# Cross-attention kernel: first-stage values three pairs behind, more buffers, moved tiles, earlier block output

### What does this kernel compute?

```python
# L0: x_c = x, x_s = ctx, both (64, 64, 256) = (batch, channel, time)
Mn = conv1x1(Wn, bn, inorm(x_c)); Mm = conv1x1(Wm, bm, inorm(x_s))
A  = softmax(einsum('bct,bcs->bts', Mn, Mm))
Ml = conv1x1(Wl, bl, x_s)
x  = conv1x1(Wo, bo, einsum('bcs,bts->bct', Ml, A)) + x_c
# L1: D 256, 16 heads of 128, 64 query rows and 64 + 1 keys per batch (the last is a bias key)
for i in (1, 2):
    h = layer_norm(x)
    x = x + softmax(q(h) @ k(ctx).T) @ v(ctx) @ wo + bo      # cross-attention i
x = x + gelu(layer_norm(x) @ w_fc1 + b_fc1) @ w_fc2 + b_fc2  # F 1024
```

### What does the change do?

In the first stage the values are multiplied three pairs behind the logits, `z_pt` gets a second buffer and `z_v` a third, and VectorE adds EPS in place of GpSimd. Block 0's statistics, normalisation and turn stand two or three pairs later. `z_x` and `z_w` lie in the space of the `v` weights. `wo` begins 128 bytes past a multiple of 2048, the context tiles 352 bytes past one; the MLP's `g` tiles begin 224 bytes past. The constants and small tiles, `q_sb`, `k_sb`, `v_sb` and `s_sb` also have other addresses. In the slots, `x_out` stands ahead of VectorE's wait for the exponential.

```diff
+W_OFF, OFF = 128, 224
...
     for n in "qkvo":
-        w_hi[n], w_at[n] = sp.put("w_hi_" + n, [P, GROUPS, PIECE], F32R)
-        w_lo[n], lo_at = sp.put("w_lo_" + n, [P, GROUPS, PIECE], F32R)
+        hi_at, lo_at = sp.at, sp.at + WEIGHT
+        if n == "o":
+            hi_at, lo_at = hi_at + W_OFF, lo_at + W_OFF
+        w_at[n] = hi_at
...
-    cx_hi, _ = sp.put("cx_hi", [P, 2, HG * P], F32R)
-    cx_lo, _ = sp.put("cx_lo", [P, 2, HG * P], F32R)
+    cx_at = sp.at + W_OFF + OFF
+    cx_hi, _ = sp.put("cx_hi", [P, 2, HG * P], F32R, cx_at)
+    cx_lo, _ = sp.put("cx_lo", [P, 2, HG * P], F32R, cx_at + PART)
...
-    z_w, _ = zs.put("z_w", [P, 4, P])
-    z_x, _ = zs.put("z_x", [P, ZX, D])
+    z_w, _ = zs.put("z_w", [P, 4, P], F32, w_at["v"] + 3 * PIECE * 4)
+    z_x, _ = zs.put("z_x", [P, ZX, D], F32, w_at["v"] + PIECE * 4)
...
-    z_pt, _ = zs.put("z_pt", [P, 2, 2, D])
-    z_v, _ = zs.put("z_v", [P, 2, 2, P])
+    z_pt, _ = zs.put("z_pt", [P, 2, 2, 2, D])
+    z_v, _ = zs.put("z_v", [P, 3, 2, P])
...
-    g_hi, _ = sp.put("g_hi", [P, FT, TOK], F32R, w_at["k"])
+    g_hi, _ = sp.put("g_hi", [P, FT, TOK], F32R, w_at["k"] + OFF)
...
 # GpSimd, z_normalise
-                e.wait_ge(S.z_mvd, i + 1)
-                e.tensor_scalar(z_rs[:, par, :], z_mv[:, par, :, 1], EPS, None, ALU.add).then_inc(S.z_eps, 1)
                 e.wait_ge(S.z_eps, i + 1)
...
-                if i == 21:
+                if i == 23:
                     rstd_of(0)
...
 # ScalarE, z_ptev and z_evac_v
-                ge(e, S.z_pv, i)
+                ge(e, S.z_pv, i - 1)
...
-                ge(e, S.z_pv, i - 1)
+                ge(e, S.z_pv, i - 2)
...
 # VectorE, z_stats
+                e.wait_ge(S.z_mvd, i + 1)
+                e.tensor_scalar(z_rs[:, par, :], z_mv[:, par, :, 1], EPS, None, ALU.add).then_inc(S.z_eps, 1)
...
-                if 13 <= i < 13 + PAIRS:
-                    first_stats(i - 13)
+                if 16 <= i < 16 + PAIRS:
+                    first_stats(i - 16)
...
-                if i > 1:
-                    z_final(i - 2)
+                if i > 2:
+                    z_final(i - 3)
...
 # VectorE, super_slot
                                 four(mx).unsqueeze(3).to_broadcast([P, 2, HG, KEYS]), ALU.subtract).then_inc(S.sub_done, 1)
+                if u == 1 and g > 0:
+                    x_out(g - 1)
                 e.wait_ge(S.exp_done, U + 1)
...
-                if u == 1 and g > 0:
-                    x_out(g - 1)
...
 # TensorE
-                if i > 1:
-                    z_values(i - 2, 0)
+                if i > 2:
+                    z_values(i - 3, 0)
                 z_logits(i)
-                if i > 1:
-                    z_values(i - 2, 1)
+                if i > 2:
+                    z_values(i - 3, 1)
```

More of the change, by code:

```diff
@@ L137, in build @@
     sp = Space(nc, base)
+    rows_sb, _ = sp.put("rows_sb", [P, K])
+    prm, _ = sp.put("prm", [P, 2, PRM])
+    small, _ = sp.put("small", [P, 3, 2 * HG])
+    mx, sm, rc = small[:, 0, :], small[:, 1, :], small[:, 2, :]
+    st6, _ = sp.put("st6", [P, PAIRS, 6])
+    mv, _ = sp.put("mv", [P, PAIRS, 2])
+    rstd, _ = sp.put("rstd", [P, PAIRS])
+    mhalf, _ = sp.put("mhalf", [P, PAIRS])
     w_hi, w_lo, w_raw, w_at = {}, {}, {}, {}
     PIECE = DC * HG * K
+    WEIGHT = GROUPS * PIECE * 4
+    sp.at = (sp.at + 2047) // 2048 * 2048
     for n in "qkvo":
-        w_hi[n], w_at[n] = sp.put("w_hi_" + n, [P, GROUPS, PIECE], F32R)
-        w_lo[n], lo_at = sp.put("w_lo_" + n, [P, GROUPS, PIECE], F32R)
-        w_raw[n], _ = sp.put("w_raw_" + n, [P, GROUPS, PIECE], F32, lo_at)
[L145 to L148, removed]
-    cx_hi, _ = sp.put("cx_hi", [P, 2, HG * P], F32R)
-    cx_lo, _ = sp.put("cx_lo", [P, 2, HG * P], F32R)
-    shared_end = sp.at
+        hi_at, lo_at = sp.at, sp.at + WEIGHT
+        if n == "o":
+            hi_at, lo_at = hi_at + W_OFF, lo_at + W_OFF
+        w_at[n] = hi_at
+        w_hi[n], _ = sp.put("w_hi_" + n, [P, GROUPS, PIECE], F32R, hi_at)
+        w_lo[n], _ = sp.put("w_lo_" + n, [P, GROUPS, PIECE], F32R, lo_at)
+        w_raw[n], _ = sp.put("w_raw_" + n, [P, GROUPS, PIECE], F32, lo_at)
+        sp.at = lo_at + WEIGHT
+        if n == "o":
+            ident, _ = sp.put("ident", [P, P])
+            lmat, _ = sp.put("lmat", [P, H, H + 1])
+            pb_sb, _ = sp.put("pb_sb", [P, PAIRS, H + 1])
+            sp.at = (sp.at + 2047) // 2048 * 2048
     h_hi, _ = sp.put("h_hi", [P, DC, TOK], F32R)
@@ L163, in build @@
     pt_sb, _ = sp.put("pt_sb", [P, 2 * HG, Q])
-    ident, _ = sp.put("ident", [P, P])
-    rows_sb, _ = sp.put("rows_sb", [P, K])
+    q_sb, shared_at = sp.put("q_sb", [P, 6, TOK])
+    v_sb, _ = sp.put("v_sb", [P, PAIRS, HG * K])
+    PART = 2 * HG * P * 4
+    cx_at = sp.at + W_OFF + OFF
+    cx_hi, _ = sp.put("cx_hi", [P, 2, HG * P], F32R, cx_at)
+    cx_lo, _ = sp.put("cx_lo", [P, 2, HG * P], F32R, cx_at + PART)
+    sp.at = cx_at + 2 * PART
+    k_sb, _ = sp.put("k_sb", [P, HG, 2 * PAIRS, KEYS])
+    s_sb, _ = sp.put("s_sb", [P, 2 * HG, KEYS])
     pbt_sb, _ = sp.put("pbt_sb", [P, TOK], F32R)
@@ L168, in build @@
     bw_f, _ = sp.put("bw_f", [H + 1, D])
[L169 to L177, removed]
+    shared_end = sp.at - 4096
     assert sp.at <= nc.sbuf_usable_end, (sp.at, nc.sbuf_usable_end)
@@ L209, in build @@
     assert zs.at <= shared_end
-    g_hi, _ = sp.put("g_hi", [P, FT, TOK], F32R, w_at["k"])
[L212 to L217, removed]
+    g_hi, _ = sp.put("g_hi", [P, FT, TOK], F32R, w_at["k"] + OFF)
+    g_lo, _ = sp.put("g_lo", [P, FT, TOK], F32R, w_at["k"] + 16384 + OFF)
+    g_raw, _ = sp.put("g_raw", [P, 4, TOK], F32, w_at["v"] + 2048)
+    b2_bc, _ = sp.put("b2_bc", [P, D], F32, w_at["v"] + 10240)
+    last_hi, _ = sp.put("last_hi", [P, 2, HG * P], F32R, w_at["v"] + 16384 + W_OFF + OFF)
+    last_lo, _ = sp.put("last_lo", [P, 2, HG * P], F32R, w_at["v"] + 20480 + W_OFF + OFF)
     def context(U):
@@ L528, in context_low @@
                 e.tensor_tensor(c_lo[:], ct_st[:], c_hi[:].bitcast(F32), ALU.subtract).then_inc(S.c_ok, 1)
+            e.wait_ge(S.consts_ok, 6)
             for i in range(ZPAIRS):
-                if i == 21:
+                if i == 23:
                     rstd_of(0)
@@ L577, in z_ptev @@
             def z_ptev(i):
-                ge(e, S.z_pv, i)
+                ge(e, S.z_pv, i - 1)
                 for b in range(2):
                     e.wait_ge(S.z_t, i * 2 + (b + 1))
-                    e.activation(z_pt[:, b].rearrange("p a t -> p (a t)"), ps_c[b][:], ACT.Copy).then_inc(S.z_pt_ev, 1)
+                    e.activation(z_pt[:, i % 2, b].rearrange("p a t -> p (a t)"), ps_c[b][:], ACT.Copy).then_inc(S.z_pt_ev, 1)
             def z_evac_m(i):
@@ L590, in z_evac_v @@
                 e.wait_ge(S.z_vmm, i + 1)
-                ge(e, S.z_pv, i - 1)
-                e.activation(z_v[:, i % 2].rearrange("p a b -> p (a b)"), ps_pr[1][:, 0:256], ACT.Copy).then_inc(S.z_v_ev, 1)
+                ge(e, S.z_pv, i - 2)
+                e.activation(z_v[:, i % 3].rearrange("p a b -> p (a b)"), ps_pr[1][:, 0:256], ACT.Copy).then_inc(S.z_v_ev, 1)
             e.wait_ge(S.z_wt_mm, 1)
@@ L871, in _ @@
                     evac(("R", 0))
-                if 13 <= i < 13 + PAIRS:
-                    first_stats(i - 13)
-                if i == 17:
+                if 16 <= i < 16 + PAIRS:
+                    first_stats(i - 16)
+                if i == 20:
                     first_aggregate()
[L876 to L879, removed]
+                if 22 <= i < 22 + PAIRS:
+                    first_normalise(i - 22)
+                if 23 <= i < 23 + PAIRS:
+                    first_turn(i - 23)
                 z_max(i, 0)
@@ L888, in _ @@
                 z_probs(i)
-            z_final(ZPAIRS - 2)
-            z_final(ZPAIRS - 1)
+            for i in range(ZPAIRS - 3, ZPAIRS):
+                z_final(i)
             for use in PROLOGUE:
@@ L1063, in z_values @@
                     ge(e, S.z_outd, i)
+                    if i == 0:
+                        e.wait_ge(S.prm_ok, 1)
                 else:
@@ L1069, in z_values @@
                             k = n ^ part
-                            ins = e.matmul(ps_o[k][halves[b], 0:P], z_v[r, i % 2, sc, 64 * b:64 * b + 64], z_pt[r, b, sc, P * k:P * k + P],
+                            ins = e.matmul(ps_o[k][halves[b], 0:P], z_v[r, i % 3, sc, 64 * b:64 * b + 64], z_pt[r, i % 2, b, sc, P * k:P * k + P],
                                            start=(part == 0 and sc == 0), stop=(part == 1 and sc == 1), skip_group_check=True)
@@ L1156, in _ @@
                 if n == 2:
-                    z_values(ZPAIRS - 2, 0)
+                    z_values(ZPAIRS - 3, 0)
                     z_transposes(ZPAIRS - 1)
[L1159 to L1162, removed]
+                    z_values(ZPAIRS - 3, 1)
+                if n in (3, 4):
+                    z_values(ZPAIRS + n - 5, 0)
+                    z_values(ZPAIRS + n - 5, 1)
```

### Where does the old version spend its time?

One profiled execution on the slowest core, in us unless ns is written; L12 is line 12 of the kernel. 1 busy time (PEld: TensorE's weight loads), 2 busy tenths in 40 slices (PEclk: granted clock), 3 DMA queues, 4 the chain that ended last, 5 costly groups with the idle time before them and its releaser, 6 DMA issues.

```text
span 2127.8 us, 61793 instructions
## 1 busy us (share of the span) xinstructions
PE 2072.2 (97%) x27467; PEld 1791.8 (84%) x27467; DVE 1080.2 (51%) x2062; ACT 1055.3 (50%) x1859; POOL 312.9 (15%) x307
## 2 busy tenths in 40 slices
PE   7888999999999999999999999999999999999999
PEld 5666888888888888888888888888888888888888
DVE  5785445454545454544445444445454545465563
ACT  5776554445454544444544444444444444445544
POOL 6893310000000000001320000000000000011110
PEclk9999999999999999999999999999999999999999
DMA  4521111111121211113421111111111111223432
GB/s 150 168 84 62 22 41 41 42 39 44 35 48 32 44 39 41 40 42 101 120 61 41 41 41 41 41 41 42 40 41 41 42 41 41 62 60 89 119 100 70
DMA packets 308467, 123.97 MB, mean 58 GB/s; under 512 B 243788, under 2 KB 293354, under 8 KB 308202
## 3 DMA queue, kind: packets, MB, share of 16 engines
q1 hardware_dynamic: 308202, 120.02, 21.5%
HBM read 73.83 MB, written 29.36 MB: 48 GB/s over the span
## 4 chain that ended last, share of the span: by engine, by line
PE 92%; POOL 3%; ACT 2%; DVE 2%; issue 1%; DMA 0%; SPq 0%; ACTq 0%; POOLq 0%; DVEq 0%
PE ps_pr L1078 54%; PE ps_o L1213 17%; PE ps_l L1181 7%; PE ps_c L1197 6%; PE ps_o L1258 4%; PE ps_l L1037 1%; ACT z_p L573 1%; DVE g_lo L862 1%; PE ps_o L1070 1%; POOL z_xn L495 1%; PE ps_pr L1128 1%; DVE z_nmx L760 1%; ACT z_pt L581 1%; POOL z_sn L496 1%; POOL z_rs L491 0%
## 5 line engine op out<-in xcount | busy, mean ns | idle before, releaser
L917 DVE TENSOR_REDUCE small<-ps_l 128x8 f32<-128x520 f32 x128 | 89.6, 700 | 573.6 <-PE ps_l L1181 573.6
L692 ACT ACTIVATE cx_hi<-ps_c 128x512 fp32r<-128x512 f32 x254 | 137.9, 595 | 406.2 <-PE ps_c L1197 376.1
L1213 PE MATMUL ps_o<-w_hi_o,cx_hi 128*128 128x256 f32 x1016 | 290.7, 286 | 0.0
L1213 PE MATMUL ps_o<-w_lo_o,cx_hi 128*128 128x256 f32 x1016 | 287.6, 283 | 0.0
L1213 PE MATMUL ps_o<-w_hi_o,cx_lo 128*128 128x256 f32 x1016 | 287.3, 283 | 0.0
L624 ACT ACTIVATE k_sb<-ps_pr,prm 128x512 f32<-128x512 f32 x256 | 176.7, 690 | 174.2 <-PE ps_pr L1078 174.2
L1078 PE MATMUL ps_pr<-h_hi,w_hi_q 128*128 128x512 f32 x640 | 257.4, 402 | 3.6 <-ACT g_raw L643 2.7
L620 ACT ACTIVATE q_sb<-ps_pr,prm 128x512 f32<-128x512 f32 x256 | 176.6, 690 | 161.6 <-PE ps_pr L1078 158.5
L1078 PE MATMUL ps_pr<-h_lo,w_hi_q 128*128 128x512 f32 x640 | 249.7, 390 | 0.4 <-issue 0.4
L1078 PE MATMUL ps_pr<-h_hi,w_lo_q 128*128 128x512 f32 x640 | 249.9, 390 | 0.0
L628 ACT ACTIVATE v_sb<-ps_pr 128x512 f32<-128x512 f32 x256 | 153.3, 599 | 175.0 <-PE ps_pr L1078 175.0
(11 more groups left out here) (155 smaller groups left out, 3827.7 us busy)
## 6 DMA issues: line engine op xcount, KB each, us to landing
x_st<-x_scratch SPq DMA_DIRECT2D x41, 512.0 KB, 3.8
pt_sb<-s_sb SPq DMA_DIRECT2D x512, 32.0 KB, 2.0
x_turned<-x_st SPq DMA_DIRECT2D x68, 128.0 KB
x_t<-x_turned SPq DMA_DIRECT2D x17, 512.0 KB, 3.8
ct_st<-ctx_t SPq DMA_DIRECT2D x16, 512.0 KB, 4.0
x_scratch<-x_st SPq DMA_DIRECT2D x16, 512.0 KB, 3.0
w_raw_q<-weights SPq DMA_DIRECT2D x12, 512.0 KB, 4.8
z_x<-x SPq DMA_DIRECT2D x32, 128.0 KB, 2.2
```

The lines of the kernel that those rows point to most:

```text
L692: e.activation(by_batch(context(U)[0], b), ps_c[b][:].rearrange("p (s q) -> p s q", q=Q), ACT.Copy).then_inc(S.cxhi_done, 1)
L917: e.reduce_max(four(mx), logits, AX.X).then_inc(S.max_done, 1)
L1213: ins = e.matmul(ps_o[ph][:, D * i:D * i + D], a[:, i, P * hh:P * hh + P], b[:, hg, D * hh:D * hh + D], start=(hg == 0 and i == 0 and hh = ...
```

### How fast was the old version?

| what | before |
|---|---|
| profiled execution, its own time | 2129.63 us |
| its span | 2127.8 us |
| TensorE busy / mean granted clock | 2072.2 us (97%) / 0.997 |
| VectorE, ScalarE, GpSimd busy | 1080.2, 1055.3, 312.9 us |
| share of the chain that ended last: PE, POOL, ACT, DVE | 92, 3, 2, 2% |
| PE busy in 60 to 100 us, in 220 to 1000 us | 33.68 of 40, 779.99 of 780 us |
| GpSimd L489 (variance + EPS), 20 to 180 us | 28 times, mean 397 ns |
| weight load of L1213, idle until DVE x_st L901, 220 to 1900 us | 5.7 us in 14 waits |
| matmuls of L1213 with the context tile | 3 x 1016 |

### Faster or slower?

The edit saved 1.3% of the run time.

The changed kernel takes 2101.62 us (median of 4 runs, 2099.34 to 2102.74), the kernel before 2128.25 us in the same comparison. The ratio is 0.9874, with a 95% interval of 0.9862 to 0.9886: 26.6 us or 1.26% faster, against a forecast of 2106 us (range 2086 to 2122).

What follows compares the result with a forecast made beforehand. The prediction took TensorE to bound the program behind the first stage, and a ring, then the engines' work, to bound a first-stage pair. Its terms gave 2127.8 - 13 - 3 - 6 = 2106 us, range 2086 to 2122 us.

Steps and rivals of the forecast that it cites:

- the earlier x_out: In the slots: x_out ahead of the exponential's wait removes up to 5.7 us of L1213's weight-load waits; overlap leaves perhaps 3 us.
- the addresses: Output matmuls, the uncertain term: a moved stationary tile may take 2 ns off each of 3048 matmuls, 6 us in all.
- first stage's ring: First stage: copy, values, logits, maximum and exponentials follow one another, 5.28 us a pair; values three behind take an earlier copy.
- The pace of a steady pair: First stage: engines' work then bounds a pair, estimated 4.8 us; 0.48 us over some 27 steady pairs is 13 us.
- The addition of EPS off GpSimd: First stage: GpSimd, busy 4.97 us a pair, gives away its 0.40 us addition; VectorE takes it up for perhaps 0.1 us.
- the first term: First stage: 4.8 us a pair in place of 5.28 us, 13 us over some 27 steady pairs.
- an excess over half of the projections' pace: Output matmuls: 119.6 ns for 256 columns against 116.5, half of the projections' 233 ns for 512, so some fixed excess each.
- strongest way to the other side: Output matmuls: offsets make context and wo reads collide, 10 ns on each of 3048 adds 30 us, giving 2142 us.

### Why was the prediction right, and where its sizes were off?

The change gained 26.6 us (2128.25 to 2101.62 us), and the prediction had 22 us (2106 us), in three terms: 13 us for the first stage, 3 us for the earlier x_out and 6 us for the addresses. Each of the three was there. The first stage's 13 us came partly from pairs that the prediction had not told apart, and the addresses were sized too small and rested on a guess.

**The main cause is the first stage's ring.** The prediction said that values two pairs behind tied copy, values, logits, maximum and exponentials into a ring of 5.28 us a pair, that three pairs behind would cut it, and that 4.8 us a pair would save 13 us. With the values put back to two pairs behind and all else kept, the kernel took 2115.29 us, 13.7 us more, and TensorE again stopped 0.99 us for the copy. With the values three behind and the moved addition of EPS, the offsets and the earlier x_out all undone, it took 2118.64 us, 9.4 us less than before. So the ring, with its buffers, the later statistics and the moved small tiles, is worth 9.4 us alone, and undoing it costs 13.7 us of the 26.6 us when the rest of the change is in place. The addresses come next with 9.3 us.

**The pace of a steady pair was sized too fast.** A pair between 100 and 107 us took 4.57 us, but four pairs took 6.4 to 6.5 us, and the mean is above the 4.8 us named. VectorE starts the statistics of two pairs 25 apart at these times, in the kernel before and then in the changed one:

```profile
35.33 0.42 DVE L745 BATCH_NORM_STATS2 z_st<-z_x 128x6 f32<-128x256 f32 x1
...
168.28 0.42 DVE L745 BATCH_NORM_STATS2 z_st<-z_x 128x6 f32<-128x256 f32 x1
```

```profile
31.69 0.42 DVE L760 BATCH_NORM_STATS2 z_st<-z_x 128x6 f32<-128x256 f32 x1
...
155.44 0.42 DVE L760 BATCH_NORM_STATS2 z_st<-z_x 128x6 f32<-128x256 f32 x1
```

That is 5.32 us a pair before and 4.95 us after, 0.37 us less and not the 0.48 us named: 9.2 us for the 25. The two pairs ahead of them gave 3.6 us more, so the 27 pairs together gave 12.8 us, and 1.6 us came behind them: 14.4 us up to the slots' first layer-norm statistics (244.1 to 229.7 us). Both extra parts stand where TensorE stopped longer for the copy in the kernel before and its granted clock then fell, to 0.50 from 32 to 34 us (the lower of its two levels, 1.2 GHz) and to 0.70 on average from 180 to 185 us; the changed kernel has 1.00 at both (2.4 GHz). The stop at 29.5 us and the slow matmuls behind it, before:

```profile
31.51 0.87 PE L1070 MATMUL ps_o<-z_pt,z_v 64*64 64x128 f32 x16 [2.05 <-ACT z_pt L581]
32.13 1.95 PE L1037 MATMUL ps_l<-z_mm,z_mn 64*64 64x256 f32 x16
```

The two groups take 0.67 and 1.04 us elsewhere. The prediction had no term for this, so it is partly luck that its 13 us lie near what was measured.

The four slow pairs stand where GpSimd splits weights. VectorE's addition of EPS took 2.06, 2.05, 2.06 and 1.98 us in them, against 0.17 us, and ended with the split (116.84 and 116.82 us for the one at 114.78 us). The chain of waits of the changed kernel from 100 to 125 us reads there:

```profile
111.22 2.07 POOL z_xn L509
113.30 1.20 POOL z_sn L510
114.50 2.32 POOL w_lo_v L532
...
117.11 1.03 POOL rstd L516
118.14 1.00 POOL z_rs L505
119.24 1.23 POOL z_xn L509
```

From the maximum of pair to pair, the timeline there has 112.52 and 118.96 us: 6.4 us for one pair. The prediction priced the addition on VectorE at 0.1 us and missed this. On balance it cost nothing: with the addition back on GpSimd the pairs beside the splits were slow as well, and the 21 pairs up to 120 us took 97.39 us against 97.64 us.

**The addition of EPS off GpSimd** was put inside the first term, as a small relief of every pair. With it alone put back the kernel took 2106.06 us, 4.4 us more, but the steady pairs did not become longer: at 120 us the two kernels stand level within 0.3 us. The loss is one pair of 9.56 us in place of 5.44 us, where block 0's `rstd` joins GpSimd's work; TensorE stopped 2.49 and 1.01 us and its granted clock fell to 0.50. With values two behind, EPS on VectorE, the later statistics of block 0 and the moved small tiles together kept no more than 0.7 us of the first stage's gain. The kernel before had GpSimd busy 37.66 of 40 us and GpSimd's lines nearly alone in the chain from 100 to 125 us, yet relieving GpSimd did not shorten a steady pair, before or behind the ring. A chain of waits names only the one that came last. What the later statistics of block 0 and the moved small tiles are worth by themselves is not shown.

**x_out ahead of the exponential's wait** was given 3 us out of 5.7 us of waits. With it alone put back the kernel took 2105.74 us, 4.1 us more, and the 14 waits came back with 5.6 us. The size was right within about 1 us.

**The addresses** are the term that was most mis-sized: 6 us forecast, 9.3 us measured (2110.91 us with both offsets at 0). The step was "2 ns off each of 3048 matmuls". Measured, 24 output matmuls went from 2.87 to 2.805 us, 2.7 ns each, about 8 us; and the MLP's second product, which the prediction left out though the change moves its g tiles too, went from 11.75 us to 11.44 or 11.56 us per 96, up to 3.2 ns on each of 768, some 2 us. That makes about 10 us by the paces, somewhat above what the run showed. The forecast's reason, an excess over half of the projections' pace, did not say why an address should matter, and the prediction's strongest way to the other side was that the same offsets add 10 ns to each matmul: that the sign came out right was luck. The weight load's record was different all the same: its median was 192 ns before, against 188 ns for the projections' loads, and is 188 ns in the changed kernel.

### What carries over to other kernels?

Where a loop on several engines is paced by a ring, read it as a sum of links that must follow one another in one iteration, and move the consumer that sits in it one iteration later before relieving the busiest engine: here that was worth 9.4 us alone. Then take the starts of all iterations, and not of two neighbours: one pair of 4.57 us hid a mean of 4.95 us, and 4.1 of the 4.4 us for the moved addition lay in a single pair. When an operand's weight loads take some ns longer than others of the same shape (192 against 188 ns here), another distance between the loaded and the moving tile is worth a try: here it took no more than two offsets and gave 9.3 us.

### What did the runs show of the hardware?

- The pace of an fp32r matmul of 256 columns with a load of 128 x 128 before each one hangs on where its two SBUF operands lie. It was 119.6 ns with both at multiples of 2048 bytes, 119.6 to 120.0 ns with both 128 bytes past, and 116.9 ns with the loaded one 224 bytes past the moving one; only these three places were tried. The load's median goes with it, 192 to 188 ns. The Trainium skill, "TensorE: Matmul & The Clock Gate", section "Wait — 56ns, not 53.3ns?", gives N / 2.4 GHz plus about 2.5 ns for bf16 matmuls back to back; by its first term 256 columns take 106.7 ns, and this case's fp32r matmuls, each with its own load, have 12.9 and 10.2 ns on top, so they differ from it by more than the addresses explain.
- GpSimd's normalisation of x, 128 x 256 fp32, took 1.23 us in one pair and 1.78 to 2.07 us in others of the same kernel, beside VectorE's instructions. It goes the other way too: VectorE's addition of EPS to 128 x 2 numbers took 0.17 us in most pairs and 1.98 to 2.06 us beside each of the four weight splits of GpSimd. The Trainium skill, "SBUF — State Buffer", section "SBUF: two separate sides", says that GpSimd and some VectorE instructions take turns for one shared pair of ports; the durations agree with it, though no run here took the VectorE instructions away.
- In the kernel before, TensorE stood idle for 2.86 us at 179.5 us, and the granted clock was 0.83 from 180 to 190 us; the logits product then took 1.93 us in place of 1.04 us. The changed kernel has 1.00 in that stretch. The stop alone does not decide it: with the values put back to two pairs behind, TensorE stood idle for the same 2.86 us at 180.2 us, and the granted clock was 1.00 from 180 to 190 us. Windows of the kernel before and of the changed kernel:

```profile
180.00:190.00 10.00, 6.72 (x68) 5.39 (x69) 5.53 (x8) 5.90 (x21) 0.00 (x0) 0.83 0.09 29
```

```profile
180.00:190.00 10.00, 9.91 (x81) 6.29 (x74) 3.65 (x5) 3.73 (x5) 1.17 (x1) 1.00 0.32 93
```
